# Sorting networks with merged exchanges, and two columns sorted in turns

## The edit

The networks come from a table, in layers of items `(m, c, first, second, low, high)`: one min and one max over m times c wire pairs that lie at fixed steps. The classes have more spare wires. Counted from the table, a group has 111 min and max instructions (LOW 40, HIGH 24, then 12, 12, 6, 11, 6) where it had 250, over nearly the same number of wires (162, 61 and 34 wire operations of 64, 128 and 256 columns where there were 157, 60 and 33). LOW and HIGH are sorted together, and both are awaited before either is weighed. In the last group, the bias b2 is added by DVE to the residual ahead of time instead of by a matmul of PE (L1467). Four scratch tiles now lie in the tile top_hot.

```diff
+EXCHANGES = {
+    14: (7, [21, 17, 1, 16, 7, 18, 10, 14, 3, 15, 5, 20], [
+        [(7, 1, (8, 1, 0), (0, 1, 0), (15, 1, 0), (0, 1, 0))],
+        [(3, 2, (0, 1, 15), (4, 1, 15), (8, 1, 4), (4, 1, 15)),
+         (1, 1, (7, 0, 0), (18, 0, 0), (11, 0, 0), (7, 0, 0))],
...
+    5: (2, [3, 0, 1, 2, 5], [
+        [(2, 1, (0, 1, 0), (4, 1, 0), (6, 1, 0), (0, 1, 0))],
+        [(2, 1, (6, 1, 0), (2, 1, 0), (4, 1, 0), (2, 1, 0))],
+        [(2, 1, (2, 1, 0), (0, 1, 0), (6, 1, 0), (0, 1, 0))],
...
+            def sort_classes(g, ks):
+                for k in ks:
+                    slots, spares, n = class_shape(g, k)
+                    dve.wait_ge(gathered[g, k], 16 * slots * n)
                 dve.wait_ge(self_in, GROUPS[g][-1] + 1)
+                networks = {k: network_steps(CLASSES[k][2])[0] for k in ks}
+                def at(k, m, c, places_):
+                    a, step_i, step_j = places_
+                    size = class_shape(g, k)[2] * C
+                    flat = wires(g, k).rearrange("p s t c -> p (s t c)")
+                    return bass.AP(flat.tensor, flat[:, a * size:].offset,
+                                   [flat.ap[0], [step_j * size, c], [step_i * size, m], [1, size]])
+                last = {}
+                for depth in range(max(len(layers) for layers in networks.values())):
+                    now = [k for k in ks if depth < len(networks[k])]
+                    mins = {}
+                    for k in now:
+                        if k in last:
+                            dve.wait_ge(*last[k])
+                        for j, (m, c, first, second, low, high) in enumerate(networks[k][depth]):
+                            if low:
+                                last[k] = mins[k, j] = note(nc.vector.tensor_tensor(
+                                    at(k, m, c, low), at(k, m, c, first), at(k, m, c, second), ALU.min))
+                    for k in now:
+                        highs = [j for j, (*_, high) in enumerate(networks[k][depth]) if high]
+                        for j in highs:
+                            m, c, first, second, low, high = networks[k][depth][j]
+                            if low:
+                                dve.wait_ge(*mins[k, j])
+                            ends = (depth, j) == (len(networks[k]) - 1, highs[-1])
+                            last[k] = note(nc.vector.tensor_tensor(
+                                at(k, m, c, high), at(k, m, c, first), at(k, m, c, second), ALU.max),
+                                sorted_ready if ends else None)
...
+            def bias_late(b):
+                n = finish_order.index(b)
+                dve.wait_ge(xr_in[n % NY], 16 * (n // NY + 1))
+                for t in range(T):
+                    last = note(nc.vector.scalar_tensor_tensor(xr[:, n % NY, t, :], b2s[:, :],
+                                                               mask[:, b * T + t:b * T + t + 1], xr[:, n % NY, t, :],
+                                                               ALU.mult, ALU.add))
...
-                for k in range(NK):
+                for k in range(HIGH, NK):
...
-                    sort_class(i, k)
+                    sort_classes(i, (LOW, HIGH) if k == HIGH else (k,))
...
-                act.wait_ge(sorted_ready, class_no(g, k) + 1)
+                act.wait_ge(sorted_ready, class_no(g, max(k, HIGH)) + 1)
...
-                nc.tensor.matmul(y, ones_f[0:1, :], b2s[:, :], start=True, stop=False, skip_group_check=True)
+                if biased:
+                    nc.tensor.matmul(y, ones_f[0:1, :], b2s[0:1, :].unsqueeze(1).to_broadcast([1, HT, C]),
+                                     start=True, stop=False, skip_group_check=True)
```

More of the change, by code:

```diff
@@ L11 @@
 AX = mybir.AxisListType
-NETWORKS = {
[14 rows of a table removed]
+EXCHANGES = {
[61 rows of a table added]
 }
@@ L34, in top_rank, with network_steps @@
     return -(-3 * (slots - 1) // 4)
[L37 to L70, removed]
+def network_steps(slots):
+    _, where, layers = EXCHANGES[slots]
+    assert len(where) == top_rank(slots + 1) + 1
+    return layers, where
 def quantile_gnn(nc, x, adj, nodemask, W1, b1, W2, b2, out):
@@ L101, in quantile_gnn @@
     RW = R_H + C
-    CLASSES = [(0, 1, 14, 3), (0, 1, 8, 3), (1, 1, 7, 2), (2, 2, 5, 2), (5, 2, 3, 2), (4, 1, 4, 2), (7, 1, 2, 1)]
+    CLASSES = [(0, 1, 14), (0, 1, 8), (1, 1, 7), (2, 2, 5), (5, 2, 3), (4, 1, 4), (7, 1, 2)]
     LOW, HIGH = 0, 1
@@ L117, in class_shape @@
     def class_shape(g, k):
-        r0, nt, slots, spares = CLASSES[k]
-        return slots, spares, 1 if k in (LOW, HIGH) else nt * len(GROUPS[g])
+        r0, nt, slots = CLASSES[k]
+        return slots, EXCHANGES[slots][0], 1 if k in (LOW, HIGH) else nt * len(GROUPS[g])
     def rows_of(i, k):
@@ L126, in pieces @@
     def pieces(k, i):
-        r0, nt, _, _ = CLASSES[k]
+        r0, nt, _ = CLASSES[k]
         if k in (LOW, HIGH):
@@ L216, in quantile_gnn @@
         top_hot = sb("top_hot", [P, FOLD, T, P], FP16)
+        past_hot = top_hot[:, :, :, :].rearrange("p q t n -> p (q t n)").bitcast(FP32)
+        top_fold = past_hot[:, 0:NF]
+        hit = past_hot[:, NF:NF + T * 2 * TOPS].rearrange("p (t k) -> p t k", t=T)
+        keep = past_hot[:, 2 * NF:2 * NF + T * 3 * SHORT].rearrange("p (t a e) -> p t a e", t=T, a=3)
+        ptmp = past_hot[:, 3 * NF:3 * NF + T * DEG].rearrange("p (t k) -> p t k", t=T)
         recm = sb("recm", [P, 2, T, RW], FP16)
@@ L236, in quantile_gnn @@
         less = sb("less", [P, T, DEG], FP16)
-        ptmp = sb("ptmp", [P, T, DEG], FP32)
         posd = sb("posd", [P, T], FP32)
@@ L249, in quantile_gnn @@
         top_cand = sb("top_cand", [P, 2, FOLD * LIST], FP32)
-        top_fold = sb("top_fold", [P, NF], FP32)
         top_list = sb("top_list", [P, 4, LIST], FP32)
@@ L256, in quantile_gnn @@
         spread = sb("spread", [P, 3, TOPS], FP32)
-        hit = sb("hit", [P, T, 2 * TOPS], FP32)
         kill = sb("kill", [P, T, 3], FP32)
@@ L260, in quantile_gnn @@
         ksum = sb("ksum", [P, T], FP32)
-        keep = sb("keep", [P, T, 3, SHORT], FP32)
         kept = sb("kept", [P, T, SHORT], FP32)
@@ L295, in quantile_gnn @@
         w2s = sb("w2s", [H, C], FP32)
-        b2s = sb("b2s", [1, HT * C], FP32)
+        b2s = sb("b2s", [P, C], FP32)
         mask8 = sb("mask8", [NT, P], mybir.dt.uint8)
@@ L432, in quantile_gnn @@
         g_passed = sem("g_passed")
-        SMALL = 16 * (5 + HT)
+        SMALL = 16 * 6
         FOLD_CONSTS, CONSTS = FOLD + 1, FOLD + 5
@@ L507, in _ @@
             sp.dma_start(w2s[:, :], W2).then_inc(small_in, 16)
-            for i in range(HT):
-                sp.dma_start(b2s[:, i * C:(i + 1) * C], b2.rearrange("(a c) -> a c", a=1)).then_inc(small_in, 16)
+            sp.dma_start(b2s[:, :], b2.partition_broadcast(P)).then_inc(small_in, 16)
             sp.wait_ge(pads_made, 1)
@@ L621, in gather @@
             def gather(g, k, i):
-                r0, nt, slots, _ = CLASSES[k]
+                r0, nt, slots = CLASSES[k]
                 for t in range(1 if i is None else nt):
@@ L931, in late_order @@
                                                  ALU.is_equal), late_hot_ready)
+            def bias_late(b):
[5 more added lines that the diff above has]
+                                                               ALU.mult, ALU.add))
+                return last
             def finish_half(b, half):
@@ L936, in finish_half @@
                 if half == 0:
-                    dve.wait_ge(xr_in[n % NY], 16 * (n // NY + 1))
                     dve.wait_ge(out_done[n % NY], stores_before(n))
@@ L1068, in _ @@
             note(nc.vector.memset(beyond[:, :], 1.0))
-            for k, (r0, nt, slots, _) in enumerate(CLASSES):
+            for k, (r0, nt, slots) in enumerate(CLASSES):
                 cap = LIST if k == LOW else slots
@@ L1103, in _ @@
                     note(nc.vector.tensor_scalar(taken[:, :], flag_ps, 0.0, None, ALU.is_gt), flag_ready)
-                for k in range(NK):
+                for k in range(HIGH, NK):
                     if k == CODED and n + 1 < len(STEPS) and STEPS[n + 1][0] == "list":
                         coded[STEPS[n + 1][1]] = code_degrees(STEPS[n + 1][1])
-                    if k < len(back):
-                        back_order(back[k])
-                    sort_class(i, k)
+                    if k - HIGH < len(back):
+                        back_order(back[k - HIGH])
+                    sort_classes(i, (LOW, HIGH) if k == HIGH else (k,))
                     for b in unweighted:
@@ L1112, in _ @@
                     unweighted = []
-                    if 1 <= k <= len(back):
-                        finish(back[k - 1])
-                    if i == LATE and k == 1:
+                    if k - HIGH < len(back):
+                        finish(back[k - HIGH])
+                    if i == LATE and k == 2:
                         late_order(GROUPS[LATE][1])
-                    if i == LATE and k == 2:
```

(24 more changed lines are left out.)

## The program it belongs to

```python
h = relu(layernorm(x))                      # 8 batches, 1024 nodes, 64 features, fp32
nb = adj > 0 (off the diagonal)             # about 4 neighbours per node, drawn at random
# nodes with more than 10 neighbours lose some of them (dilation); the node itself is a neighbour
sv = sort(h of the neighbours, per feature) # ragged length m
agg = sum over tau in (0.25, 0.5, 0.75) of weight * (sv[lo]*(1-frac) + sv[hi]*frac)   # pos = tau*(m-1)
out = x + (relu((h + agg) @ W1 + b1) @ W2 + b2) * nodemask
```

## The kernel as it stood

| | |
|---|---|
| time, median of 3 (lowest to highest) | 541.96 us (539.07 to 542.46) |
| profiled execution: time, span | 539.93 us, 537.9 us |
| DVE busy | 448.2 us (83%) |
| PE busy | 360.6 us (67%) |
| POOL busy | 355.2 us (66%), 320 gathers, 97.4 us of idle "issue" between them |
| ACT busy | 280.0 us (52%) |
| DVE min (L907), max (L916) | 516 in 112.3 us, 484 in 104.8 us |
| of these 64, 128, 256 columns wide | 628, 240, 132 instructions |
| chain that ended last | DVE 50%, PE 32%, ACT 10%, issue 5% |

### One profiled run, no edit

The page is one execution under the profiler, slowest core; times in us unless marked ns, Lnnn a source line. Parts: engine busy times, 40 slices in busy tenths (PEclk is TensorE's granted clock), DMA queues, the critical chain, the costliest instruction groups (busy, mean ns, idle before and its releaser), DMA issues.

```text
span 537.9 us, 10226 instructions
## 1 busy us (share of the span) xinstructions
PE 360.6 (67%) x3041; PEld 231.8 (43%) x3041; DVE 448.2 (83%) x2047; ACT 280.0 (52%) x887; POOL 355.2 (66%) x357
## 2 busy tenths in 40 slices
PE   2593768769044477683859768575759967887786
PEld 0271444537033246353324536435224833475433
DVE  4676999998999968799999959898999999999402
ACT  5836666676323478565414876620132882375541
POOL 5004777777777777777787777777787777774000
PEclk9996695969655678757859868968678578966998
DMA  8993766666511116577412214531112411123001
GB/s 265 304 311 119 219 173 192 183 177 189 138 25 27 24 24 206 168 211 196 90 19 43 46 25 104 144 63 27 24 19 45 84 24 25 33 52 56 1 1 43
DMA packets 56227, 55.36 MB, mean 103 GB/s; under 512 B 40936, under 2 KB 42856, under 8 KB 56168
## 3 DMA queue, kind: packets, MB, share of 16 engines
q1 hardware_dynamic: 29288, 39.96, 23.7%
q0 software_dynamic: 10240, 10.51, 12.1%
q10 hardware_dynamic: 16640, 4.20, 3.5%
HBM read 48.34 MB, written 6.29 MB: 102 GB/s over the span
## 4 chain that ended last, share of the span: by engine, by line
DVE 50%; PE 32%; ACT 10%; issue 5%; SPq 1%; DMA 1%; DVEq 0%; ACTq 0%
DVE arena L907 13%; DVE arena L916 10%; PE ps L1428 8%; DVE onehot L696 6%; PE ps L1368 6%; PE ps L1446 3%; ACT parts L1246 3%; ACT arena L1228 3%; PE ps L1406 3%; ACT signs L1132 2%; PE ps L1469 2%; PE ps L1455 1%; PE ps L1462 1%; PE ps L1435 1%; DVE top_hot L763 1%
## 5 line engine op out<-in xcount | busy, mean ns | idle before, releaser
L631 POOL DMA_INDIRECT arena<-table,nidx x232 | 246.5, 1062 | 108.1 <-issue 70.1
L631 POOL DMA_INDIRECT arena<-table,ntop x88 | 101.0, 1148 | 27.3 <-issue 27.3
L907 DVE TENSOR_TENSOR arena<-arena 128x64 f32<-128x64 f32 (+2 forms) x516 | 112.3, 264 | 6.7
L1428 PE MATMUL ps<-arena,ident 128*128 128x64 f32 (+2 forms) x336 | 79.8, 415 | 51.5 <-ACT arena L1224 27.0
L916 DVE TENSOR_TENSOR arena<-arena 128x64 f32<-128x64 f32 (+2 forms) x484 | 104.8, 260 | 1.2
L1428 PEld LDWEIGHTS ps<-arena,ident 128*128 128x128 f32 x336 | 64.0, 275 | 66.6 <-ACT arena L1228 29.3
L1132 ACT ACTIVATE signs<-adj_ring,below 128x1024 f16<-128x1024 f32 x64 | 72.9, 1144 | 6.2 <-DMA adj_ring<-in_adj 6.0
L1228 ACT ACTIVATE arena<-arena,wgt 128x64 f32<-128x64 f32 x256 | 62.5, 335 | 19.1 <-DVE arena L916 19.1
L1446 PE MATMUL ps<-onehot,parts 128*128 128x512 f16 x112 | 37.9, 506 | 31.0 <-DVE onehot L696 15.4
L1368 PE MATMUL ps<-signs,top_hot 128*128 128x256 f16 x256 | 44.5, 357 | 0.0
L1356 PE MATMUL ps<-signs,eyes 128*128 128x512 f16 x128 | 42.2, 463 | 0.0
(11 more groups left out here) (179 smaller groups left out, 570.1 us busy)
## 6 DMA issues: line engine op xcount, KB each, us to landing
adj_ring<-in_adj SPq DMA_DIRECT2D x64, 512.0 KB
arena<-table,nidx POOLq DMA_INDIRECT x232, 2.6
table<-xh ACTq DMA_DIRECT2D x8, 256.0 KB, 2.7
h_rows<-xh ACTq DMA_DIRECT2D x8, 256.0 KB, 3.4
xr<-in_x SPq DMA_DIRECT2D x8, 256.0 KB
out<-yb SPq DMA_DIRECT2D x6, 256.0 KB, 2.8
arena<-table,ntop POOLq DMA_INDIRECT x88, 2.6
out<-yb SPq DMA_DIRECT2D x4, 128.0 KB, 2.2
```

Source lines behind the costliest of these rows:

```text
L631: pool.indirect_dma_start(out=to, out_offset=None, in_=tables[g][0:last + 1, :], in_offset=bass.IndirectOffsetOnAxis(ap=idx, axis=0), boun ...
L907: mins.append(note(nc.vector.tensor_tensor(G[:, mn, :, :], G[:, sa, :, :], G[:, sb_, :, :], ALU.min)))
L1428: last = nc.tensor.matmul(bank[:, fill:fill + n, :], ident[:, :], G[:, where[r], :, :], start=first and r == 0, stop=False, skip_group_che ...
```

## Forecast, written ahead of the run

DVE sets the pace in the sorts: 6 to 7 us saved per group, about 20 us over three groups. POOL's gathers set a floor, giving 515 to 518 us. Predicted 521 us, 8 times in 10 within 514 to 531.

## On the chip

The kernel now needs 3.8% more time.

The changed kernel takes 561.66 us (median of 4, 561.42 to 562.34) against 541.55 us: the ratio is 1.0381 (95% interval 1.0345 to 1.0417), slower. The forecast was 521 us.

The account below looks back on a forecast made before the run.

Parts of the forecast that it names:

- the gathers run at their own pace: POOL's gathers beside the sorting: run without a real pause from 46.4 to 490.4 us and won't get faster.
- a fixed floor: POOL's gathers until 490.4 us, then the last class's sort, weighing and sum, give a span of 515 to 518 us.
- The floor's own arithmetic: After the gathers: last class sorted from about 494, summed from about 498, the 20 us behind it 2.5 us shorter.
- the four bias matmuls: Behind the last class's sum: four matmuls of 0.62 us drop out, 2.5 us less.
- The saving of VectorE: Sorting LOW and HIGH on DVE: about 24 us per group falls to some 17 to 18, 6 to 7 us less.
- The class of seven slots: Sorting the class with seven slots: merging wins 1 us, as each merged instruction waits for the one before.
- that of five: Sorting the class with five slots: merging wins nothing.
- three groups' savings would simply add up: Sort steps: 6 to 7 us saved per group, and three groups shift what follows by about 20 us.
- The strongest way to no gain: Exposed waits between dependent merged instructions eat the saving and weighing LOW later lengthens ACT's part; time stays near 541 us.

## Looking back

### Why the prediction was wrong

The main cause of the slowdown is that the GpSimd gathers were held off. Sorting the two columns LOW and HIGH in turns filled the waits of VectorE for 13 us and more, and one gather per group stood until VectorE's first pause: four gathers of 10.9 to 13.1 us, each over 0.86 to 0.87 us behind that pause, pushed the last gather from 490.4 to 534.5 us, and the kernel ended 26.0 us after it. A pause of some 0.04 us after each shared layer, nothing else, brought the time from 561.66 to 533.31 us (from 1.038 to 0.989 of the kernel before). The turns and the order of steps that comes with them, without merging, cost 5.0% (567.44 us). That the pauses are the cure is shown; how VectorE holds a gather is not. In that run without merging the four long gathers, of 10.2 to 11.1 us, ended while VectorE still ran without a pause (the first at 149.74, the next pause at 152.79).

- **That the gathers run at their own pace was the step that failed.** The prediction read POOL as a fixed floor, without a pause from 46.4 to 490.4 us, that "won't get faster". It got slower. The trace before had the sign: gathers of 4.49 and 4.63 us among ones of 1.0, at 275.33 and 398.53 us. This is the first, with VectorE's rows at its end:

```profile
275.33 4.49 POOL L631 DMA_INDIRECT arena<-table,ntop  x1 [0.30 <-issue]
278.48 0.48 DVE L916 TENSOR_TENSOR arena<-arena 128x64 f32<-128x64 f32 x3
278.99 0.50 DVE L907 TENSOR_TENSOR arena<-arena 128x64 f32<-128x64 f32 x3
```

It ended at 279.82, 0.86 us behind VectorE's first pause (278.96); until then VectorE ran one-hot and sorting instructions without a break. The Trainium skill's page "SBUF — State Buffer", section "Who interferes with whom", says that a VectorE instruction with two SBUF inputs contends with a GpSimd instruction that reads SBUF, and that the one that comes second is blocked. These traces agree in part: the gathers, which take their indices from SBUF, were held beside min and max with two SBUF inputs. But that section has the block last for one whole instruction, where here it lasted for a run of dozens, over 10 us; and it reports that VectorE's two-input `tensor_tensor`, which these min and max are, did not stall a DMA. There the measurement decides.

- **The floor's own arithmetic was right.** From the last gather to the end the prediction had 25 to 28 us (515 to 518 less 490.4); it took 26.0. The last class's sum to the end fell from 537.9 - 518.07 = 19.8 to 560.5 - 543.48 = 17.0 us, with the four bias matmuls gone, where 2.5 us less was forecast. This holds where the gathers set the end. With the columns one after the other the kernel ended 42.7 us after the last gather (493.7 of 536.4 us), and VectorE's waits show none for gathers: there the gathers were no floor.

- **The saving of VectorE was there, and somewhat larger.** LOW and HIGH took 24.6 us in the first sort before (137.60 to 162.96, less 0.7 for two weights) and 15.5 us after (136.65 to 152.18), 9 us less where 6 to 7 were forecast. Merged but one after the other they took 17.7 us (137.81 to 155.49). The class of seven slots went from 8.8 to 7.3 us and that of five from 8.9 to 8.6, where 1 us and nothing were counted.

- **That three groups' savings would simply add up was the second step that failed, unseen behind the first.** With the gathers freed, by the pause or by sorting the columns one after the other, the kernel took 533.3 or 534.7 us, not 521. The change had also moved the making of the second finished batch's order behind both columns, so TensorE, which turns that batch before it sums the group, waited for it. With the columns one after the other and that order back between them the kernel took 519.18 us, and this wait of TensorE was 5.4 instead of 26.0 us (15.4 in the kernel before). So the forecast of 521 describes the merging without the turns and without the moved order. That it is met so closely there is in part luck: that kernel ended 30.4 us after the last gather (487.4 of 517.8 us), not 25 to 28, but the last gather came 3 us earlier than before.

- **The strongest way to no gain was the wrong one.** It feared that dependent merged instructions would expose waits and eat the saving. The waits are there, 0.03 to 0.04 us each, and they are useful: with them put back behind each shared layer the gathers got through.

### What to carry to other kernels

When GpSimd gathers run beside VectorE, be wary of filling VectorE's last pauses with two-input operations: look in the trace whether single gathers are long, and whether they end just behind a pause of VectorE. Here a short wait about every two microseconds cost less than a gather that stands for ten. When two steps of a loop are joined, check what stood between them in the engine's order; who waits for it may be another engine.

### What the runs showed of the hardware that was not expected

A gather of 1.0 us stood for up to 13.13 us beside VectorE's fp32 min and max without a pause, wide or narrow (up to 11.1 us with instructions of 64 columns only). Where the long gather stood beside the merged instructions it ended 0.86 to 0.87 us behind a pause of 0.03 us. With a pause of 0.04 us about every 2 us, gathers in the same stretch of the first sort took 1.0 to 1.4 us. Not settled: beside the narrow instructions the long gather ended without a pause of VectorE (149.74, where the next pause came at 152.79), and in the changed kernel a gather of 1.04 us ran at 138.45, inside a stretch without a pause. No run tests whether it takes two inputs. A few gathers of 4.5 to 4.9 us begin at or within a run of eight one-hot instructions, which have one tensor input, where other gathers beside such runs take 1.2 us; no run here tells what sets them apart.
